# Third batch tile's x0 operands by matmul, batches of 1, 1, 1, 1, 2 and 2 tiles, and gathers that wait for weight loads

## The chip, the cores and the metric

The kernel runs on the 8 cores of one Trainium2 chip. Each core works alone on 64 of the 512 rows of the batch; nothing is exchanged. The metric is the device time in microseconds of the slowest core. Three executions of the kernel before took 183.42, 183.46 and 196.03 us; the median is 183.46.

## The reference

For each of 512 samples, 64 ids each pick one row of 16 numbers out of a table of their own (`e = stack([tbl_f[ids[:, f]] ...])`, shape 512 x 64 x 16). On it a compressed interaction network of three layers of 128 units is run. With `x0 = e` and `x` the layer's input (first `x0` itself), a layer is

```python
z = jnp.einsum('bhd,bfd->bhfd', x, x0).reshape(B, h * f, d)
x = jnp.einsum('oc,bcd->bod', W, z) + b[None, :, None]
outs.append(x.sum(axis=2))
```

The three sums, 3 x 128 per sample, and 16 dense features go through a small net: 400 to 512 and 512 to 256 with relu, then 256 to 1. All is float32.

## The kernel before

**Tiles.** A core's 64 samples times 16 embedding dimensions are 1024 columns, cut into 8 tiles of 128 columns (8 samples). `emb` holds the gathered rows. Each of the 32 gathers (line 307, an indirect DMA issued by POOL) fetches 128 table rows, so a tile takes four of them.

**Batches.** Layer 1 works on batches of tiles, `BATCHES` (line 44): tile 0, tile 1, tiles 2 and 3, tiles 4 and 5, tiles 6 and 7. For each batch four units of products are formed on DVE (`form`, lines 412 to 436): `z` is a field's row times a shifted set of other rows. PE multiplies each unit's four 128-row slices by layer 1's weights into the bank `acc` (`layer1_unit`, line 706), and one more pair of matmuls adds the squares (line 711). ACT and DVE then take `acc` out as `x1_hi` and `x1_lo` (lines 561 and 448).

**Two ways to lay out x0.** `form` needs the embeddings in two layouts, `xs` (shifted by 8, 16, 24, 32 fields) and `pair` (rotated by the unit's number). For batches below `SELECTED` = 2, PE makes both with 0/1 matrices: `select_shifts` and `select_pairs`, 16 small matmuls each (line 649) into PSUM. `xs` is copied out by ACT and DVE, one half each (lines 556 and 441); `pair` is read by `form` from PSUM. For the other batches SP stores the gathered rows to DRAM three times over (`store_x0`, line 268) and loads them back in both layouts (`load_x0`, lines 275 and 279). SP does this batch after batch behind the eight loads of W1, and waits first for all gathers of the batch.

**Layer 2.** For each tile, 16 quads of four fields follow (`layer2_quad`): three 128x512 matmuls into one of five PSUM banks (lines 732, 733, 736: W1 and x1 are split in a high and a low part). A bank is consumed either by DVE, which multiplies by x0 and adds (line 472), or by ACT, which multiplies only (line 582), and POOL then adds ACT's products up (line 354). W1 comes in eight pieces of 512 KB. ACT rounds a piece (line 539), and DVE or POOL subtracts to get the low part (lines 409 and 315). Quads 2k and 2k+1 of tile 0 need piece k. Layer 3 goes by gram matrices, `gram_of` (line 749).

**What sets the order.** All is written out by hand. PE, DVE and ACT walk over the same list of places (tile, quad). Dictionaries say what else is done at a place: `UNIT_AT` and `FORM_AT` (layer 1 of a later batch), `SHIFTS_AT` and `PAIRS_AT` (the layout by matmul), `TURN_AT` (`turn_x0`: x0 transposed for the multiplications of layer 2, line 692), `GRAM_AT`. So layer 1 of tiles 2 and 3 is done within tile 1, that of tiles 4 and 5 within tile 3. Each engine runs its own list in order.

**POOL's list and the head.** POOL issues gathers 0 to 15, splits W1's piece 4, issues gathers 16 to 18, splits piece 6, and then interleaves its additions of tiles 0, 1 and 2 with the gathers 19 to 22, 23 to 27 and 28 to 31 (`LATE_GATHERS`, line 71). Gather 23 is the last that batch (4, 6) needs. In the head, ACT rounds pieces 0, 1 and 2 before it takes `x1_hi` of tile 0:

```python
            for k in range(3):
                round_w1(k)
            act.wait_ge(small_in, 48)
            take_x1_hi(0)
```

The products of tile 0 need the two halves of W0's pairs (`w0_in[0]`, `w0_in[1]`, 1 MB each), which SP loads ahead of W1; the second half is issued when the first gather has landed.

Of the kernel before, what the change touches and what calls it, by code (L numbers as in the profile page):

```python
# [31 lines left out]
HALVES = 2  # L32
GATHERS = CORE_B // HALVES
TILE_GATHERS = TILE_B // HALVES
# [6 lines left out]
PAIR_SHIFT = 8  # L41
REPEATS = 3
SEL_W = REPEATS * FIELDS
BATCHES = ((0, 1), (1, 2), (2, 4), (4, 6), (6, 8))
Z_COLS = max(end - first for first, end in BATCHES) * P
Z_SLOTS = 4


SELECTED = 2
SKIP = BATCHES[SELECTED - 1][1] * P  # L50


# [14 lines left out]
PIECE_COLS = FIELDS * HID // W1_PIECES  # L67
PIECE_QUADS = QUADS // W1_PIECES

W1_GPSIMD = {16: (4,), 19: (6,)}  # L70
LATE_GATHERS = {0: (19, 23), 1: (23, 28), 2: (28, GATHERS)}

# [4 lines left out]
SPLIT_AT = {(0, 3): 3, (0, 6): 5, (0, 12): 7}  # L77
UNIT_AT = {(0, 8): (1, 0), (0, 9): (1, 1), (0, 10): (1, 2), (0, 12): (1, 3),
# [3 lines left out]
FORM_AT = {(0, 4): (1, 0), (0, 5): (1, 1), (0, 6): (1, 2), (0, 9): (1, 3),  # L82
# [3 lines left out]
TURN_AT = {(0, 13): 1, (1, 6): 2, (3, 4): 3, (5, 0): 4}  # L86
SHIFTS_AT, PAIRS_AT = {(0, 1): 1}, {(0, 3): 1}
BLOCKS_AT = {0: (0, 1), 1: (2,), 3: (3,), 5: (4,)}
GRAM_AT = {(2, 4): 0, (3, 4): 1, (4, 0): 2} | {(T + 1, 13): T for T in range(3, TILES - 2)}


# [11 lines left out]
def batch_of(tile):  # L103
    return next(g for g, (_, end) in enumerate(BATCHES) if tile < end)

# [7 lines left out]
def adds_before(tile):  # L113

    return owned("A", tile, 0) + tile


def build(nc, ids, tables, dense, w0a, w0b, w0sq, w1, w2, bias, bias1, wt1, wt1d, bt1, wt2, bt2, wt3, sel, mask, fold, out):
    x0_scratch = nc.dram_tensor("x0_scratch", (SEL_W, ROWS), F32, kind="Internal").ap()

    with ExitStack() as ctx:
# [3 lines left out]
        def ps(name, shape):  # L125
            return ctx.enter_context(nc.psum_tensor(name, shape, F32))

        def sem(name):
            return ctx.enter_context(nc.semaphore(name))

        def sb_twice(name, other, shape):

            with nc.sbuf_tensor(other, shape, F32) as whole:
# [56 lines left out]
        y_ps = ps("y", [P, Y_BANKS, QUAD_COLS])  # L190
        y = [y_ps[:, n, :] for n in range(Y_BANKS)]
        acc = ps("acc", [P, QUAD_COLS])
        gram_banks = ps("gram_ps", [P, ROW_GROUPS, QUAD_COLS])
        gram_ps = [gram_banks[:, r, :] for r in range(ROW_GROUPS)]
# [2 lines left out]

        half = P // HALVES
        xs_ps = [[banks[:, h, 0:UNIT * half].rearrange("p (k n) -> p k n", n=half) for h in range(HALVES)]
                 for banks in (y_ps, gram_banks)]  # L200
        pair_ps = [banks[:, :, 0:UNITS * half].rearrange("p h (m n) -> p h m n", n=half)
                   for banks in (y_ps[:, HALVES:2 * HALVES, :], gram_banks)]
        fill_ps = y[4]
        turned_ps = [gram_ps[1], gram_ps[0], gram_ps[0], acc, acc]

        early_bank, *top1_banks = [y[(TILES * QUADS + n) % Y_BANKS] for n in range(1 + TOP1 // P)]
        top1_ps = [bank[:, 0:CORE_B] for bank in top1_banks]
# [5 lines left out]
        w0_in = [sem(f"w0_in_{h}") for h in range(2)]  # L213
        w0sq_in = sem("w0sq_in")
        w1_in = [sem(f"w1_in_{k}") for k in range(W1_PIECES)]
# [3 lines left out]
        first_gathered = sem("first_gathered")  # L219
        gathered = [sem(f"gathered_{g}") for g in range(len(BATCHES))]  # L220
        x0_stored, x0_loaded = ([None] * SELECTED + [sem(f"x0_{s}_{g}") for g in range(SELECTED, len(BATCHES))]
                                for s in ("stored", "loaded"))
# [20 lines left out]
        def _(sp):  # L243
# [10 lines left out]
            def load_w1(k):  # L254
                cols = slice(k * PIECE_COLS, (k + 1) * PIECE_COLS)
                sp.dma_start(w1_whole[:, cols], w1[:, cols]).then_inc(w1_in[k], 16)

            def store_x0(g):

                first, end = BATCHES[g]  # L260
                width = (end - first) * P
                sp.wait_ge(gathered[g], 16 * (end - first) * TILE_GATHERS)
                for h in range(HALVES):
                    src = emb[h * FIELDS:(h + 1) * FIELDS, first * HALF_TILE:end * HALF_TILE]
                    src = src.rearrange("p (r n) -> p r n", r=1)
                    dst = bass.AP(x0_scratch.tensor, first * P + h * width // 2,
                                  [[ROWS, FIELDS], [FIELDS * ROWS, REPEATS], [1, width // 2]])
                    sp.dma_start(dst, src.to_broadcast([FIELDS, REPEATS, width // 2])).then_inc(x0_stored[g], 16)
# [16 lines left out]
            for k in range(W1_PIECES):  # L285
                load_w1(k)
            for g in range(SELECTED, len(BATCHES)):
                store_x0(g)
# [14 lines left out]
        def _(pool):  # L303
            def gather(first, end):

                for n in range(first, end):
                    pool.indirect_dma_start(  # L307
                        out=emb[:, n * EMBED:(n + 1) * EMBED], out_offset=None, in_=tables,
                        in_offset=bass.IndirectOffsetOnAxis(ap=rows[:, n:n + 1], axis=0),
                    ).then_inc(gathered[batch_of(n // TILE_GATHERS)] if n else first_gathered, 16)  # L310

            def split_w1(k):
                cols = slice(k * PIECE_COLS, (k + 1) * PIECE_COLS)
                pool.wait_ge(w1_rounded, k + 1)
                pool.tensor_tensor(w1_lo[:, cols], w1_whole[:, cols], w1_hi[:, cols].bitcast(F32),  # L315
                                   ALU.subtract).then_inc(w1_split[k], 1)
# [11 lines left out]
                    mask_b.to_broadcast(shape), ALU.mult).then_inc(blocks_ready, 1)  # L328

            pool.wait_ge(rows_ready, 1)  # L330
            done = 0
            for gathers, pieces in W1_GPSIMD.items():
                gather(done, gathers)
                done = gathers
                for k in pieces:
                    split_w1(k)
# [3 lines left out]
            for T in range(TILES):  # L340
                par = T % 2
                first, step, mine = owned("A", T, 0), adds_before(T), OWNERS[T].count("A")
                next_gather, end_gather = LATE_GATHERS.get(T, (0, 0))

# [13 lines left out]
                gather(next_gather, end_gather)  # L358
                for g in BLOCKS_AT.get(T, ()):
                    form_blocks(g)  # L360
# [19 lines left out]
        def _(dve):  # L380
# [31 lines left out]
            def form(g, m):  # L412
# [4 lines left out]
                cols = slice(first * P, end * P)  # L417
                if g < SELECTED:
                    dve.wait_ge(xs_copied, HALVES * (g + 1))
# [115 lines left out]
        def _(act):  # L535
# [5 lines left out]
            def square(g):  # L541

                first, end = BATCHES[g]
                width = (end - first) * P
                if g < SELECTED:
                    act.wait_ge(xs_copied, HALVES * (g + 1))
# [60 lines left out]
            for T in range(TILES):  # L607

                act.wait_ge(x0t_ready, batch_of(T) + 1)
                for q in range(QUADS):  # L610
                    if (T, q) in SHIFTS_AT:
                        copy_shifts(SHIFTS_AT[T, q])
                    if (T, q) in TURN_AT:
                        take_x0t(TURN_AT[T, q])
                    if (T, q) in ROUND_AT:
# [28 lines left out]
        def _(pe):  # L644
# [30 lines left out]
            def turn_x0(g):  # L675
                first, end = BATCHES[g]

                if g < SELECTED:
                    pe.wait_ge(xs_copied, HALVES * (g + 1))
# [107 lines left out]
            for T in range(TILES):  # L787
                for q in range(QUADS):
                    if (T, q) in SHIFTS_AT:
                        select_shifts(SHIFTS_AT[T, q])  # L790
                    if (T, q) in PAIRS_AT:
                        select_pairs(PAIRS_AT[T, q])
                    if (T, q) in TURN_AT:
                        turn_x0(TURN_AT[T, q])
                    if (T, q) in UNIT_AT:
# [117 lines left out]
```

## Time and profile before

| | |
|---|---|
| median of three runs | 183.46 us |
| profiled execution, device time | 183.23 us |
| its span on the slowest core (core 7) | 181.4 us |
| spans of cores 0 to 7 | 172.8, 176.6, 174.4, 177.5, 173.3, 180.2, 181.0, 181.4 us |
| busy on core 7: PE, DVE, ACT, POOL | 160.6, 122.8, 85.6, 129.7 us |

A span runs from a core's first instruction to its last; 1.8 us of the device time lie outside the slowest one. An engine's busy time is an average over stages: the kernel has a head (loads, layer 1 of the first tile), eight tiles of layer 2 with other work between, and a tail (the end of layer 3 and the net). Rows of a timeline say when an instruction started, how long it took, and in brackets how long its engine had been idle and what ended that.

### The profile page before, as it was taken

What the parts mean: (1) busy time and instruction counts of PE and PEld (TensorE: products, weight loads), DVE (VectorE), ACT (ScalarE), POOL (GpSimd) and SP (SyncE); (2) the same over time, 40 slices, a digit from 0 to 9 for tenths busy, and PEclk for the clock granted to TensorE, in tenths of its full rate; (3) what the DMA queues carried; (4) which work ended last, traced back from release to release, by engine and by line L of the source; (5) the groups of instructions that cost most, each with busy time, mean ns of one, the idle gap of its engine ahead of it and who ended that gap; (6) DMA issues with size and microseconds to landing.
All of it is one profiled execution on the core that took longest, in us unless ns stands there. A gap on an engine that the chain in (4) does not pass through costs nothing.

```text
span 181.4 us, 3028 instructions; the slowest of 8 cores (172.8 to 181.4 us)
## 1 busy us (share of the span) xinstructions
PE 160.6 (88%) x988; PEld 127.8 (70%) x988; DVE 122.8 (68%) x353; ACT 85.6 (47%) x263; POOL 129.7 (71%) x113
## 2 busy tenths in 40 slices
PE   0970198999989999993999999999999999999995
PEld 0440196797758887881788878778887878887994
DVE  1130396898999978885597487789757976788101
ACT  2010424897443236854443457575346867752211
POOL 1788730589999999999999898839936987974000
PEclk9996579999999999999699888999999988899999
DMA  4859995375000002754018897000009950000000
GB/s 55 227 131 308 264 323 190 93 114 54 3 4 5 0 0 49 114 80 52 2 45 128 113 220 217 27 0 0 2 7 303 260 192 0 0 2 5 4 4 0
DMA packets 9314, 16.30 MB, mean 90 GB/s; under 512 B 2114, under 2 KB 7234, under 8 KB 9042
## 3 DMA queue, kind: packets, MB, share of 16 engines
q1 hardware_dynamic: 7698, 15.71, 34.5%
q0 software_dynamic: 1024, 0.26, 3.3%
q10 hardware_dynamic: 576, 0.13, 0.4%
q8 instruction: 8, 0.13, 0.3%
q14 instruction: 8, 0.07, 0.1%
HBM read 15.51 MB, written 0.59 MB: 89 GB/s over the span
## 4 chain that ended last, share of the span: by engine, by line
PE 58%; POOL 18%; DMA 12%; issue 8%; ACT 2%; SPq 1%; DVE 0%; POOLq 0%; ACTq 0%
PE y L732 12%; PE y L733 11%; PE acc L706 11%; PE y L736 11%; DMA pair<-x_scratch 7%; POOL emb L307 7%; POOL acc_p L354 5%; POOL w_lo L315 3%; PE gram_ps L749 3%; DMA emb<-in_tables,rows 3%; PE y L764 2%; PE acc L764 2%; DMA x_scratch<-emb 1%; POOL acc_p L365 1%; DMA ids_info<-in_ids 1%
## 5 line engine op out<-in xcount | busy, mean ns | idle before, releaser
L472 DVE SCALAR_TENSOR_TENSOR acc_v<-y,x0t,acc_v 128x128 f32<-128x128 f32 x264 | 73.1, 342 | 18.3 <-PE y L736 17.9
L582 ACT ACTIVATE prod<-y,x0t 128x128 f32<-128x128 f32 x216 | 61.7, 371 | 43.7 <-PE y L736 39.0
L354 POOL TENSOR_TENSOR acc_p<-acc_p,prod 128x512 f32<-128x512 f32 x38 | 52.1, 1371 | 10.7 <-ACT prod L582 8.2
L732 PE MATMUL y<-w_hi,x_hi 128*128 128x512 f32 x128 | 56.3, 440 | 0.4 <-DVE w_lo L409 0.3
L733 PE MATMUL y<-w_lo,x_hi 128*128 128x512 f32 x128 | 52.2, 407 | 0.0
L736 PE MATMUL y<-w_hi,x_lo 128*128 128x512 f32 x128 | 52.0, 406 | 0.0
L307 POOL DMA_INDIRECT emb<-in_tables,rows x32 | 34.6, 1082 | 10.5 <-issue 5.2
L706 PE MATMUL acc<-z,w_sb 128*128 128x256 f32 (+1 forms) x160 | 32.6, 352 | 9.6 <-issue 8.8
L706 PEld LDWEIGHTS acc<-z,w_sb 128*128 128x128 f32 x160 | 27.5, 203 | 13.2 <-issue 9.8
L732 PEld LDWEIGHTS y<-w_hi,x_hi 128*128 128x128 f32 x128 | 25.3, 198 | 8.7 <-issue 2.8
L736 PEld LDWEIGHTS y<-w_hi,x_lo 128*128 128x128 f32 x128 | 25.4, 198 | 5.8
L733 PEld LDWEIGHTS y<-w_lo,x_hi 128*128 128x128 f32 x128 | 25.5, 199 | 4.8
L434 DVE TENSOR_TENSOR z<-pair,xs 128x1024 f32<-128x1024 f32 x12 | 19.5, 1623 | 2.3 <-DMA pair<-x_scratch 2.3
L365 POOL TENSOR_TENSOR acc_p<-acc_p,acc_v 128x512 f32<-128x512 f32 x7 | 10.9, 1553 | 2.9 <-DVE acc_v L472 2.8
L539 ACT ACTIVATE w_hi<-w_whole 128x1024 fp32r<-128x1024 f32 x8 | 8.6, 1076 | 7.8 <-issue 7.6
L315 POOL TENSOR_TENSOR w_lo<-w_whole,w_hi 128x1024 fp32r<-128x1024 f32 x2 | 5.4, 2722 | 9.4 <-ACT w_hi L539 9.4
L590 ACT ACTIVATE gram<-gram_ps 128x260 f32<-128x260 f32 x15 | 8.4, 671 | 7.7 <-PE gram_ps L749 7.7
L354 POOL TENSOR_TENSOR acc_p<-prod 128x512 f32<-128x512 f32 x8 | 11.1, 1391 | 0.6
L755 PE MATMUL y<-sel_sb 128*128 128x512 f32 (+1 forms) x10 | 6.0, 747 | 4.5 <-DMA sel_sb<-in_sel 4.5
L409 DVE TENSOR_TENSOR w_lo<-w_whole,w_hi 128x1024 fp32r<-128x1024 f32 x6 | 8.3, 1405 | 0.4 <-ACT w_hi L539 0.4
L424 DVE TENSOR_TENSOR z<-y,xs 128x512 f32<-128x512 f32 x4 | 2.6, 685 | 7.8 <-issue 7.8
L561 ACT ACTIVATE x_hi<-acc,bias_sb 128x256 fp32r<-128x256 f32 (+1 forms) x5 | 2.2, 432 | 11.5 <-PE acc L711 11.5
(81 smaller groups left out, 106.2 us busy)
## 6 DMA issues: line engine op xcount, KB each, us to landing
w_whole<-in_w SPq DMA_DIRECT2D x8, 512.0 KB, 16.1
w_early<-in_w SPq DMA_DIRECT2D x1, 2048.0 KB, 19.3
z<-in_w SPq DMA_DIRECT2D x1, 2048.0 KB, 10.2
xs<-x_scratch SPq DMA_DIRECT2D x3, 512.0 KB, 6.3
pair<-x_scratch SPq DMA_DIRECT2D x6, 256.0 KB, 11.1
w_sb<-in_w0a SPq DMA_DIRECT2D x2, 512.0 KB
gram<-in_w0b SPq DMA_DIRECT2D x2, 512.0 KB
xs<-in_wt SPq DMA_DIRECT2D x1, 768.0 KB, 11.5
```

The costliest lines, as they stand in the source:

```text
L307: pool.indirect_dma_start(out=emb[:, n * EMBED:(n + 1) * EMBED], out_offset=None, in_=tables, in_offset=bass.IndirectOffsetOnAxis(ap=rows[ ...
L315: pool.tensor_tensor(w1_lo[:, cols], w1_whole[:, cols], w1_hi[:, cols].bitcast(F32), ALU.subtract).then_inc(w1_split[k], 1)
L354: pool.tensor_tensor(acc_p[:], sum_of, prod[:, (first + a) % PRODS], ALU.add).then_inc(added, 1)
L365: pool.tensor_tensor(acc_p[:], acc_p[:], acc_v[:, par], ALU.add).then_inc(added, 1)
L434: dve.tensor_tensor(z[:, n % Z_SLOTS, :, 0:width], operand.rearrange("p (k n) -> p k n", k=1).to_broadcast([P, UNIT, width]), xs[:, :, col ...
L472: op = dve.scalar_tensor_tensor(acc_v[:, par, k, :], y_f, x0t[:, T, f:f + 1], bias1_rows[:, :] if first else acc_v[:, par, k, :], ALU.mult ...
L539: act.activation(w1_hi[:, cols], w1_whole[:, cols], ACT.Copy).then_inc(w1_rounded, 1)
L582: op = act.activation(prod[:, mine % PRODS, k, :], y[n % Y_BANKS][:, k * HID:(k + 1) * HID], ACT.Copy, scale=x0t[:, T, f:f + 1])
L706: mm = pe.matmul(acc[:, 0:width], w0_sb[:, m * UNIT + k, :], z[:, n % Z_SLOTS, k, 0:width], start=m == 0 and k == 0, stop=False)
L732: pe.matmul(bank[:, :], x1_hi[:, cols], w1_hi[:, w], start=True, stop=False)
L733: pe.matmul(bank[:, :], x1_hi[:, cols], w1_lo[:, w], start=False, stop=False)
L736: pe.matmul(bank[:, :], x1_lo[:, cols], w1_hi[:, w], start=False, stop=True).then_inc(y_done, 1)
```

## The change

Batches become (0,1), (1,2), (2,3), (3,4), (4,6), (6,8), and `SELECTED` becomes 3: tile 2's operands are laid out by PE at places (1,1) and (1,3), those of tile 3 go through DRAM alone. Layer 1 of tile 3 moves into tile 2; the places of tiles 4 to 7 stay. On POOL, gathers 6 and 7 wait for the second half of W0, gather n from 8 to 15 waits for W1's piece n - 8; piece 4 is split after gather 13 instead of 15, piece 6 after gather 15 instead of 18, and gathers 16 to 18 move into tile 0's additions.

```diff
-BATCHES = ((0, 1), (1, 2), (2, 4), (4, 6), (6, 8))
+BATCHES = ((0, 1), (1, 2), (2, 3), (3, 4), (4, 6), (6, 8))
-SELECTED = 2
+SELECTED = 3
-W1_GPSIMD = {16: (4,), 19: (6,)}
-LATE_GATHERS = {0: (19, 23), 1: (23, 28), 2: (28, GATHERS)}
+HEAD_GATHERS = 6
+W1_GPSIMD = {14: (4,), 16: (6,)}
+LATE_GATHERS = {0: (16, 23), 1: (23, 28), 2: (28, GATHERS)}
            (1, 7): (2, 0), (1, 9): (2, 1), (1, 11): (2, 2), (1, 13): (2, 3),
-           (3, 6): (3, 0), (3, 8): (3, 1), (3, 10): (3, 2), (3, 12): (3, 3),
-           (5, 4): (4, 0), (5, 6): (4, 1), (5, 8): (4, 2), (5, 11): (4, 3)}
+           (2, 7): (3, 0), (2, 9): (3, 1), (2, 11): (3, 2), (2, 13): (3, 3),
+           (3, 6): (4, 0), (3, 8): (4, 1), (3, 10): (4, 2), (3, 12): (4, 3),
+           (5, 4): (5, 0), (5, 6): (5, 1), (5, 8): (5, 2), (5, 11): (5, 3)}
...
-TURN_AT = {(0, 13): 1, (1, 6): 2, (3, 4): 3, (5, 0): 4}
-SHIFTS_AT, PAIRS_AT = {(0, 1): 1}, {(0, 3): 1}
-BLOCKS_AT = {0: (0, 1), 1: (2,), 3: (3,), 5: (4,)}
+TURN_AT = {(0, 13): 1, (1, 12): 2, (2, 6): 3, (3, 4): 4, (5, 0): 5}
+SHIFTS_AT, PAIRS_AT = {(0, 1): 1, (1, 1): 2}, {(0, 3): 1, (1, 3): 2}
+BLOCKS_AT = {0: (0, 1), 1: (2,), 2: (3,), 3: (4,), 5: (5,)}
...
-        turned_ps = [gram_ps[1], gram_ps[0], gram_ps[0], acc, acc]
+        turned_ps = [gram_ps[1], gram_ps[0], gram_ps[0], acc, acc, acc]
...
             pool.wait_ge(rows_ready, 1)
-            done = 0
+            gather(0, HEAD_GATHERS)
+            pool.wait_ge(w0_in[1], 32)
+            gather(HEAD_GATHERS, 2 * TILE_GATHERS)
+            done = 2 * TILE_GATHERS
             for gathers, pieces in W1_GPSIMD.items():
-                gather(done, gathers)
+                for n in range(done, gathers):
+                    pool.wait_ge(w1_in[n - 2 * TILE_GATHERS], 16)
+                    gather(n, n + 1)
```

`FORM_AT` changes as `UNIT_AT` does: tile 3's products are formed at (2,4), (2,6), (2,8) and (2,10). The layout banks `xs_ps` and `pair_ps` get a third entry, the same banks as for tile 1.

## Rows read from the trace of the kernel before

**Rows 1.** Spans of cores: us, mean granted TensorE clock.

```profile
core 5: 180.2 us, clock 0.959
core 6: 181.0 us, clock 0.940
core 7: 181.4 us, clock 0.931
```

**Rows 2.** Stretches, core 7: length, busy PE, PEld, DVE, ACT, POOL; clock, DMA share, GB/s.

```profile
13.70:28.60 14.90, 5.98 (x36) 5.73 (x36) 5.96 (x9) 3.58 (x5) 8.47 (x9) 0.66 0.99 304
28.60:47.40 18.80, 18.51 (x116) 14.93 (x117) 16.90 (x41) 14.10 (x40) 12.82 (x9) 1.00 0.48 83
47.40:67.80 20.40, 19.59 (x88) 15.78 (x87) 18.63 (x48) 7.41 (x26) 19.19 (x17) 1.00 0.02 3
67.80:79.80 12.00, 12.00 (x54) 9.22 (x53) 9.84 (x37) 9.00 (x30) 11.06 (x11) 1.00 0.51 79
79.80:105.80 26.00, 22.88 (x95) 17.83 (x93) 17.75 (x47) 10.13 (x33) 24.04 (x20) 0.89 0.50 76
```

**Rows 3.** The same columns for tiles 0 and 3 on core 6.

```profile
27.60:51.00 23.40, 21.57 (x116) 16.94 (x117) 19.58 (x41) 14.22 (x40) 14.62 (x11) 0.85 0.44 119
...
83.30:105.40 22.10, 21.29 (x95) 16.82 (x93) 17.83 (x47) 10.17 (x33) 20.55 (x16) 0.95 0.38 58
```

**Rows 4.** Timelines of ACT and PE, core 3, end of the head.

```profile
25.40 1.06 ACT L539 ACTIVATE w_hi<-w_whole 128x1024 fp32r<-128x1024 f32 x1 [1.03 <-DMA w_whole<-in_w]
...
20.51 3.55 PE L706 MATMUL acc<-z,w_sb 128*128 128x128 f32 x16 [4.41 <-DVE z L424]
...
26.76 0.51 PE L732 MATMUL y<-w_hi,x_hi 128*128 128x512 f32 x1 [2.11 <-ACT x_hi L561]
```

**Rows 5.** PE timelines, head: first layer 1 matmuls, core 7, then core 5.

```profile
21.93 5.11 PE L706 MATMUL acc<-z,w_sb 128*128 128x128 f32 x31 [8.25 <-issue]
...
28.45 5.58 PE L706 MATMUL acc<-z,w_sb 128*128 128x128 f32 x32 [14.07 <-DVE z L424]
```

**Rows 6.** PE timeline, core 7, tile 0: layout, a unit, squares, turn.

```profile
29.49 1.11 PE L649 MATMUL gram_ps<-emb,sel_sb 64*128 64x64 f32 x16
30.53 0.50 PE L732 MATMUL y<-w_hi,x_hi 128*128 128x512 f32 x1
...
36.74 1.05 PE L706 MATMUL acc<-z,w_sb 128*128 128x128 f32 x8
37.55 0.48 PE L732 MATMUL y<-w_hi,x_hi 128*128 128x512 f32 x1
...
43.10 0.39 PE L711 MATMUL acc<-z_sq,w0sq_sb 128*128 128x128 f32 x2
...
44.33 0.43 PE L692 MATMUL gram_ps<-sel_sb,xs 64*128 64x64 f32 x2
```

**Rows 7.** Lines 424 and 434 on core 7: duration ns min/median/max, first and last start.

```profile
L424 DVE TENSOR_TENSOR z<-gram_ps,xs x4: 678/683/684, 34.4 to 39.8; 128x512 f32<-128x512 f32 x4
...
L434 DVE TENSOR_TENSOR z<-pair,xs x12: 1254/1362/2607, 51.8 to 128.1; 128x1024 f32<-128x1024 f32 x12
```

**Rows 8.** Chain of waits (gather 23, load): start, us; list of waits; core 7.

```profile
66.73 2.40 DMA emb<-in_tables,rows
...
73.36 12.47 DMA pair<-x_scratch
...
PE acc L692 <- DMA pair<-x_scratch: 3.1, 1, 3.1
```

**Rows 9.** Page: GB/s in 40 slices, DMA queues; timelines of POOL (gather 15), SP.

```profile
GB/s 55 227 131 308 264 323 190 93 114 54 3 4 5 0 0 49 114 80 52 2 45 128 113 220 217 27 0 0 2 7 303 260 192 0 0 2 5 4 4 0
...
q0 software_dynamic: 1024, 0.26, 3.3%
...
23.25 1.08 POOL L307 DMA_INDIRECT emb<-in_tables,rows  x1 [0.27 <-issue]
...
29.41 2.47 SPq L268 DMA_DIRECT2D x_scratch<-emb  x2
```

More of the change, by code:

```diff
@@ L199, in build @@
         xs_ps = [[banks[:, h, 0:UNIT * half].rearrange("p (k n) -> p k n", n=half) for h in range(HALVES)]
-                 for banks in (y_ps, gram_banks)]
+                 for banks in (y_ps, gram_banks, gram_banks)]
         pair_ps = [banks[:, :, 0:UNITS * half].rearrange("p h (m n) -> p h m n", n=half)
-                   for banks in (y_ps[:, HALVES:2 * HALVES, :], gram_banks)]
+                   for banks in (y_ps[:, HALVES:2 * HALVES, :], gram_banks, gram_banks)]
         fill_ps = y[4]
-        turned_ps = [gram_ps[1], gram_ps[0], gram_ps[0], acc, acc]
+        turned_ps = [gram_ps[1], gram_ps[0], gram_ps[0], acc, acc, acc]
         early_bank, *top1_banks = [y[(TILES * QUADS + n) % Y_BANKS] for n in range(1 + TOP1 // P)]
```

5 rows, old and new, of the table FORM_AT are left out of this document.

## The prediction, made before the changed kernel ran

> **What bounds the kernel now.** The spans come first [rows 1]: cores 5, 6 and 7 end within 1.2 us of each other, at different clocks. A gain has to reach all three of them, not only core 7, whose page this is. Next comes the cut of core 7's span into stages [rows 2]. In the head (13.7 to 28.6 us) the DMA engines are busy for 0.99 of the time and PE for 6.0 of 14.9 us. In tile 2, which holds quads and one gram product only, PE is busy for all of 12.0 us: 0.7 us of it is the gram product, so a quad costs PE 11.3 / 16 = 0.71 us. Tile 1 takes 20.4 us with PE at 19.6 and DVE at 18.6 busy; both are nearly full. Tile 3 takes 26.0 us, of which PE is idle for 3.1 us.
>
> Third is the head in detail. On core 3 ACT waits for a piece of W1 until 25.4 us, rounds it, and only then takes x1_hi; PE's first quad follows at 26.76, after a wait for just that [rows 4]. That piece is number 2, as the program's order has it. So where nothing else is late, tile 0 starts about 1.4 us after W1's piece 2 has landed, and the earlier wait of PE for the products of tile 0 costs nothing by itself. Cores 7 and 5 are exceptions: there PE's first layer-1 matmuls start after 8.25 and 14.07 us of idling [rows 5]. On core 7 tile 0 then follows layer 1 at once and takes 18.8 us at full clock, while on core 6 it starts 1 us earlier and takes 23.4 us at a mean clock of 0.85 [rows 2, 3]. The long wait and the slow clock thus replace each other to a good part: 28.6 + 18.8 = 47.4 against 27.6 + 23.4 = 51.0 for the start of tile 1.
>
> Last, the load of tiles 4 and 5. Gather 23 is issued at 66.7 us, the load through DRAM takes 12.5 us from 73.4, and PE waits 3.1 us for it at the turn of tile 3 [rows 8]. On core 6, PE is idle for 22.1 - 21.3 = 0.8 us in tile 3 [rows 3], which I take to be the same wait.
>
> **The change, part by part.**
>
> *Tile 1.* Layer 1 of two tiles becomes that of one. Added on PE are 32 small matmuls in two groups. One group takes from 29.49 to the next quad at 30.53, 1.04 us [rows 6], so 2.1 us. A unit of 128 columns takes from 36.74 to 37.55, 0.81 us [rows 6], and four take 3.25. The squares and the turn are at most 0.4 us each, by the busy times of those rows [rows 6]. Tile 1 on PE: 11.3 + 2.1 + 3.25 + 0.8 = 17.4 us. DVE loses four products of 1024 columns from SBUF, 1.25 to 2.6 us each, and gets four of 512 columns with one operand in PSUM at 0.68 us [rows 7], and a copy of 256 columns that I put at no more than one of these. With four at about 1.75 us (7.0) replaced by 3.4 us, its 18.6 become 15.0, below PE's 17.4. ACT's half of the copy lies beside it: ACT is busy for 7.4 of 20.4 us. If this slack of DVE were gone, the copies would hold up the second group of matmuls. I take 17.4 us: 3.0 less than now.
>
> *Tile 2.* It gets the units, squares and turn of tile 3: 12.0 + 3.25 + 0.8 = 16.05 us. A new wait comes in here: the turn at (2,6) goes into `acc`, and the unit one quad later must wait until ACT has taken it out, behind a gram copy and a scaling. I allow 0.45 us (bounds: none, if ACT is early; 1.4 us, two quads, if it lags by as much). Products of 512 columns from SBUF cost half of line 434's range, 0.63 to 1.3 us [rows 7]; four of them and DVE's 9.8 us stay under 16. Tile 3's operands have some 25 us to come through DRAM. I take 16.5 us, 4.5 more than now.
>
> A rule of the Trainium skill speaks against these four products: by "SBUF — State Buffer", section SBUF: two separate sides, a DVE operation with two SBUF inputs and a GpSimd operation that reads SBUF lock the shared port pair for a whole instruction, and the other fully blocks. The trace bears it out in kind: line 434's longest product is 1.35 us longer than its shortest [rows 7]. By the rule the delay does not shrink with the width; with POOL busy for 11.1 of tile 2's 12.0 us, four products of 0.63 + 1.35 us and 9.8 make DVE 17.7 us, and the time would be 1.2 us above mine.
>
> Together tiles 1 and 2 take 33.9 instead of 32.4 us: **+1.5 us** on every core. The columns that PE multiplies stay the same; what is new is the layout, 2.1 us, and what comes back is tile 1's waiting for DVE.
>
> *POOL.* Gather 23 stays behind the first addition of tile 1. Up to there the number of additions is unchanged; three gathers move behind the split of piece 6, and two move behind that of piece 4, which costs 2 x 1.2 us. DVE's long two-operand products leave tile 1, beside which POOL's additions now run slower. I set these against each other and leave gather 23 at 66.7 us (bounds: 2.4 us later, 1.5 us earlier). The new waits come ahead of the splits: POOL idles there until ACT's rounding anyway.
>
> *The load.* The turn of tiles 4 and 5 on core 7 comes 1.5 us later, so 1.6 of the 3.1 us of waiting remain; on core 6 none. SP issues as many transfers as before, and tile 3's store waits behind nothing that is needed soon.
>
> *The head.* Gathers 8 to 10 instead of 8 to 15 are issued by the time piece 2 lands. By the page, 32 gathers take 3.3% of all engines' span, 6.0 us [rows 9], 0.19 us each: five fewer are worth up to 0.95 us. Some had not run by then, so I take **-0.5 us** (bounds: 0 and 1.0) for cores where piece 2 decides. On core 7 layer 1 decides, and I leave it as it is.
>
> *Sum against the profiled execution, 183.23 us, of which 181.4 are core 7's span.* Core 7: 181.4 + 1.5 - 1.6 (its wait falls from 3.1 to 1.6) = 181.3, rounded with core 5's 180.2 + 1.5 - 0.5 = 181.2 and core 6's 181.0 + 1.5 - 0.8 - 0.5 = 181.2. The slowest core ends at 181.3 us; with the 1.83 us outside, **183.1 us**. The profiled execution lies 0.2 us below the median of 183.46, so this is no change.
>
> **The rivals.**
>
> *Faster: tile 0 gets its full clock on every core.* If the second half of W0 lands earlier, PE's idle time before tile 0 is cut up differently; cores with 23.4 us at a clock of 0.85 would take 18.8 as core 7 does [rows 2, 3]. Core 6 would gain 4.6 us. Core 7 would have to lose its 8.25 us of waiting too and start where core 3 does, at 26.8 less 0.5; tile 1 then starts at 45.1 instead of 47.4. With its load's wait gone as well the slowest is core 7 at 181.3 - 2.3 - 1.6 = 177.4, or **179.2** us of device time. For it: three of the slow cores lose their time in the head. Against it: PE now finishes layer 1 earlier and idles longer until piece 2, and idling is what stands ahead of the low clock (0.66 in the head of core 7).
>
> *Slower: the spaced gathers land too late.* PE's layout of tile 1's operands at (0,1) needs gathers 6 and 7, which now start only when W0 is in, and then travel beside W1. On core 3 the second half of layer 1 starts at 20.5 [rows 4], with an addition and a product on DVE between, so W0 is in by about 19. At 1.3 us a gather, gather 7 is issued by 21.6. Gather 15 was issued by 24.3 us, and SP, idle until then, could store its batch only at 29.4, 5.1 us later [rows 9]. So gather 7 would land at 26.7, and PE gets to (0,1) at 26.8 + 1.3 = 28.1. That is close, and the forecast takes no wait. If it lands only when W1 does, at about 31 by the rate in the slices [rows 9], PE loses some 3 us on core 3 and, getting there at 26.5, 4.6 us on a core that is earlier, and falls to the low clock again; 181.3 + 4.6 is 185.9, with the 1.83 and half a microsecond of clock 188.2. It decides from a landing later than 28 us on. I name **188**.
>
> The Trainium skill has the rule for this: by "DMA: Bandwidth & Descriptors", section Queues, rings and completion order, the semaphore increment of a transfer is a strongly ordered write, which lands only after every earlier write of that DMA engine, across its queues. The 5.1 us of gather 15 agree with it, beside 2.4 us for gather 23 with no load under way [rows 8].
>
> *The layout is not hidden.* Selection, copy, selection and product form one chain through PE, ACT and DVE. If tile 1 stays at 20.4 us, tiles 1 and 2 take 36.9, 4.5 more: the load's wait vanishes altogether, 181.4 + 4.5 - 3.1 = 182.8 on core 7, but core 5 ends at 184.2, **186.0** us in all.
>
> That the waits of rows 5 end earlier is no rival of its own: core 6 starts tile 0 a microsecond before core 7, at 27.6, and ends only 0.4 us before it [rows 1, 3].
>
> **How the numbers follow.** The forecast, 183.1, gets 0.47, the rival with the layout in the open 0.13, the faster one 0.22, the slower one 0.18. About 2% is what a measurement of this kernel can tell from no change: 179.8 and 187.1 us. So faster 0.22, same 0.60, slower 0.18. The bounds of the parts (+0.95 and -0.45 for the wait on ACT, -0.5 and +0.5 in the head, the load's wait from 0 to 4) put the forecast's own range at 181 to 185.5. The range for 8 in 10 reaches to both outer rivals: 178.5 to 188.
>
> **What would show it.** Tile 1 from 20.4 to about 17.4 us, tile 2 from 12.0 to about 16.5; two groups of line 649's matmuls in tile 1 with no idling before the second; DVE's products of tile 2 at 0.68 us; PE's wait at the turn of tile 3 shorter or gone; tile 0's start still 1.4 us behind piece 2 and no idling of PE at (0,1). Wrong would be: a wait of PE for the gathers in tile 0, tile 0 under 20 us on core 6, tile 1 still near 20 us, or a load of tiles 4 and 5 that comes later than now by more than PE does.

## The result, and the profile after

The changed kernel takes 181.15 us in the median against 183.63 us for the kernel before on the same chip; the ratio is 0.987, with a 95% interval of 0.984 to 0.990. That is a small gain, within 2%. (The medians are over all executions; the ratios, here and below, leave out those in which one die stood behind the other at a low clock or the time lay over 1.5% above the fastest of its kernel, such as 200.6 and 184.04 us.) The profiled execution takes 180.93 us, its slowest core 179.1.

The spans of the changed kernel's cores, to be read beside [rows 1]:

```profile
core 3: 179.1 us, clock 0.971
...
core 5: 175.0 us, clock 0.980
core 6: 174.9 us, clock 0.980
core 7: 177.8 us, clock 0.968
```

The three cores that set the time before ended 5.2, 6.1 and 3.6 us earlier. Core 3, which took 177.5 us, got 1.6 us slower and is now the slowest. So the gain is no shorter path. The late cores lost their delays, and the path that every core walks got longer.

The longer path is in the cut by stages. These are tiles 0 to 3 of the changed kernel on core 3: length, then busy PE, PEld, DVE, ACT, POOL; clock, DMA share, GB/s:

```profile
27.40:51.10 23.70, 21.44 (x116) 16.81 (x117) 19.73 (x41) 14.28 (x40) 16.49 (x13) 0.86 0.31 91
51.10:69.10 18.00, 18.00 (x117) 14.75 (x116) 14.59 (x49) 7.54 (x27) 16.72 (x18) 1.00 0.03 3
69.10:85.80 16.70, 16.56 (x89) 13.20 (x89) 12.90 (x43) 9.68 (x34) 15.35 (x15) 1.00 0.43 66
85.80:106.30 20.50, 20.50 (x95) 16.26 (x94) 16.70 (x45) 9.93 (x33) 19.18 (x16) 1.00 0.45 87
```

Tile 1 takes 18.0 and tile 2 16.7 us, on all eight cores alike; tile 1 is now bound by PE alone (busy 18.00 of 18.00). Together they take 34.7 us instead of 32.4 [rows 2]. From the start of tile 1 to the end of its span every core now takes 127.9 to 128.8 us. Before it was 125.6 us on a core without long waits in that part (core 4: 173.3 - 47.7), but 134.0 on core 7.

The head has lost its long waits. PE on core 5, which had idled for 14.07 us ahead of the first layer-1 matmuls [rows 5]: start, us, operation, in brackets the idle time ahead and what ended it:

```profile
13.75 2.02 PE L715 MATMUL acc<-z,w_sb 128*128 128x128 f32 x16 [0.32 <-DVE z L433]
17.20 2.02 PE L715 MATMUL acc<-z,w_sb 128*128 128x128 f32 x16 [1.42 <-DVE z L433]
...
22.64 0.50 PE L741 MATMUL y<-w_hi,x_hi 128*128 128x512 f32 x1 [2.84 <-ACT x_hi L570]
...
24.90 1.97 PE L658 MATMUL gram_ps<-emb,sel_sb 64*128 64x64 f32 x16 [1.03 <-DMA emb<-in_tables,rows]
```

Tile 0 starts at 22.64 there instead of 34.8 us. It then takes 24.4 us, as the clock falls to half (1.2 GHz) at its start: the group of layout matmuls takes 1.97 us instead of 1.11 [rows 6]. So tile 1 starts 6.5 us earlier, at 47.1 instead of 53.6.

What the 14 us were a wait for can be read from the kernel before. PE, then DVE, on core 5 ("remote": the profile does not tell what ended the wait):

```profile
12.67 1.09 PE L649 MATMUL y<-emb,sel_pair_sb 64*128 64x64 f32 x16
...
27.62 1.29 DVE L424 TENSOR_TENSOR z<-y,xs 128x512 f32<-128x512 f32 x2 [9.19 <-remote]
28.82 1.21 DVE L404 TENSOR_TENSOR w_sb<-w_sb,gram 128x1024 f32<-128x1024 f32 x1
```

DVE's first product (line 424) waits for PE's layout of tile 0 and its copy, and for no weights; W0's second half (line 404) is added up behind it, without a wait. The profile has the layout's last matmul done at 13.76 us, yet the product starts at 27.62. So the wait was for a late signal from PE to DVE, not for late weights. On the seven cores with such a wait, in three profiles with gathers unspaced, the product starts 8.0 to 14.3 us behind the layout; on the 32 cores of the four profiles with gathers spaced and no fills, 0.1 to 0.4 us. Why the signal is late is not shown.

The last of the four lines of core 5 further up is a new wait, 1.03 us for gathers 6 and 7. On core 6 it is longest. PE there:

```profile
24.82 1.97 PE L658 MATMUL gram_ps<-emb,sel_sb 64*128 64x64 f32 x16 [2.11 <-DMA emb<-in_tables,rows]
```

POOL on core 6, gathers 6 and 7:

```profile
15.63 1.81 POOL L310 DMA_INDIRECT emb<-in_tables,rows  x1 [4.24 <-DMA gram<-in_w0b]
17.75 0.94 POOL L310 DMA_INDIRECT emb<-in_tables,rows  x1 [0.30 <-issue]
```

Gather 6 waits 4.24 us for W0, gather 7 follows at 17.75, and PE gets them 7.1 us after that, where gather 23, with no load under way, took 2.40 [rows 8]. Four cores wait so, for 0.7 to 2.1 us; none of them is the slowest. By the Trainium skill ("DMA: Bandwidth & Descriptors", Queues, rings and completion order) a transfer's semaphore write lands behind the earlier writes of its DMA engine on all queues; the 7.1 us agree with that. No run separates this from a gather whose own packets are slowed by the loads.

### The profile page after: what moved, and what is told of

It is laid out like the page before. It is cut to its first block, busy times and chain, and to the rows that moved or that the text cites. A ratio compares the mean times of both kernels' runs of the same rounds, so it can differ in the third digit from the quotient of the medians.

```text
span 179.1 us, 3180 instructions; the slowest of 8 cores (173.4 to 179.1 us)
## 1 busy us (share of the span) xinstructions
PE 162.6 (91%) x1054; PEld 128.7 (72%) x1054; DVE 124.0 (69%) x360; ACT 86.3 (48%) x267; POOL 129.5 (72%) x114
## 4 chain that ended last, share of the span: by engine, by line
PE 79%; DMA 7%; issue 6%; DVE 4%; SPq 2%; ACT 1%
PE y L741 18%; PE y L745 16%; PE y L742 16%; PE acc L715 13%; DMA w_whole<-in_w 7%; DVE w_lo L418 3%; PE gram_ps L758 3%; PE gram_ps L658 3%; PE y L773 2%; PE acc L773 2%; DVE acc_v L481 1%; PE gram_ps L844 1%; PE acc L701 1%; PE acc L720 1%; SPq L259 1%
## 5 line engine op out<-in xcount | busy, mean ns | idle before, releaser
L481 DVE SCALAR_TENSOR_TENSOR acc_v<-y,x0t,acc_v 128x128 f32<-128x128 f32 x264 | 73.1, 343 | 19.4 <-PE y L745 18.9
L742 PE MATMUL y<-w_lo,x_hi 128*128 128x512 f32 x128 | 51.1, 399 | 0.0
L310 POOL DMA_INDIRECT emb<-in_tables,rows x32 | 35.8, 1119 | 18.4 <-DMA gram<-in_w0b 6.5
L715 PE MATMUL acc<-z,w_sb 128*128 128x128 f32 (+1 forms) x192 | 33.4, 321 | 4.7 <-DVE z L433 4.5
L715 PEld LDWEIGHTS acc<-z,w_sb 128*128 128x128 f32 x192 | 29.7, 201 | 8.6 <-DVE w_sb L413 4.4
L443 DVE TENSOR_TENSOR z<-pair,xs 128x1024 f32<-128x1024 f32 (+1 forms) x12 | 14.8, 1235 | 0.0
L548 ACT ACTIVATE w_hi<-w_whole 128x1024 fp32r<-128x1024 f32 x8 | 8.5, 1068 | 10.6 <-DMA w_whole<-in_w 10.5
L418 DVE TENSOR_TENSOR w_lo<-w_whole,w_hi 128x1024 fp32r<-128x1024 f32 x6 | 11.2, 1867 | 2.4 <-ACT w_hi L548 2.4
L764 PE MATMUL y<-sel_sb 128*128 128x512 f32 (+1 forms) x10 | 7.2, 880 | 4.4 <-DMA sel_sb<-in_sel 4.4
L374 POOL TENSOR_TENSOR acc_p<-acc_p,acc_v 128x512 f32<-128x512 f32 x7 | 9.0, 1283 | 0.4 <-DVE acc_v L481 0.3
L413 DVE TENSOR_TENSOR w_sb<-w_sb,gram 128x1024 f32<-128x1024 f32 x2 | 2.5, 1225 | 9.3 <-DMA gram<-in_w0b 9.3
L764 PEld LDWEIGHTS y<-sel_sb 128*128 128x128 f32 x10 | 2.8, 302 | 7.5 <-DMA sel_sb<-in_sel 4.4
```

The costliest lines, as they stand in the source:

```text
L310: pool.indirect_dma_start(out=emb[:, n * EMBED:(n + 1) * EMBED], out_offset=None, in_=tables, in_offset=bass.IndirectOffsetOnAxis(ap=rows[ ...
L374: pool.tensor_tensor(acc_p[:], acc_p[:], acc_v[:, par], ALU.add).then_inc(added, 1)
L418: dve.tensor_tensor(w1_lo[:, cols], w1_whole[:, cols], w1_hi[:, cols].bitcast(F32), ALU.subtract).then_inc(w1_split[k], 1)
L443: dve.tensor_tensor(z[:, n % Z_SLOTS, :, 0:width], operand.rearrange("p (k n) -> p k n", k=1).to_broadcast([P, UNIT, width]), xs[:, :, col ...
L481: op = dve.scalar_tensor_tensor(acc_v[:, par, k, :], y_f, x0t[:, T, f:f + 1], bias1_rows[:, :] if first else acc_v[:, par, k, :], ALU.mult ...
L715: mm = pe.matmul(acc[:, 0:width], w0_sb[:, m * UNIT + k, :], z[:, n % Z_SLOTS, k, 0:width], start=m == 0 and k == 0, stop=False)
```

## Experiments: the two halves of the change

My theory after the traces: spacing the gathers removes the long waits of the head; the new groups, with the layout by TensorE, cost 2.3 us and remove the waits for loads. The rival gave the gain to the groups alone, by way of the clock.

**The spacing alone.** The kernel before with POOL's new order:

```diff
-W1_GPSIMD = {16: (4,), 19: (6,)}
-LATE_GATHERS = {0: (19, 23), 1: (23, 28), 2: (28, GATHERS)}
+HEAD_GATHERS = 6
+W1_GPSIMD = {14: (4,), 16: (6,)}
+LATE_GATHERS = {0: (16, 23), 1: (23, 28), 2: (28, GATHERS)}
...
-                gather(done, gathers)
+                for n in range(done, gathers):
+                    pool.wait_ge(w1_in[n - 2 * TILE_GATHERS], 16)
+                    gather(n, n + 1)
```

> The batches, the layout and the places of the kernel before; only POOL's gathers are spaced. Theory 1, the spacing carries the gain and the groups cost: the first layer-1 matmul starts at 13.6 to 15.1 us on every core as in the changed kernel, the waits of 8.25 and 14.07 us stay away, tile 0 starts at 21.7 to 27.4 us, tiles 1 and 2 take 20.4 + 12.0 = 32.4 us instead of 34.7, and the time is 2.3 us less than the changed kernel's minus what the load of tiles 4 and 5 gives back (a wait of up to 3 us at the turn of tile 3): 179 to 181 us. Theory 2, the groups carry the gain, because they spread the small matmuls and so keep the clock granted in full: the stretches at 0.81 come back in tiles 4 and 6 or so, about 5 us on a core, and the time is 183 us or more.

Measured: 182.42, 184.75, 187.0 and 198.53 us; the ratio, without the last two, is 1.014 (1.001 to 1.026). The kernel before scattered as much on that chip, mostly from 179.63 to 188.84 us, so this shows no gain rather than a loss. Theory 1 missed the time; theory 2 has it about right, but not its reason, as no core shows 0.81. The head did what theory 1 says: no wait over 4.3 us in layer 1 of tile 0, and tile 1 starts at 43.9 to 49.8 us, earlier than in the changed kernel. But tile 1 takes 21.7 to 27.2 us. Core 3, tiles 1 and 2 by stage:

```profile
46.90:74.00 27.10, 22.31 (x87) 17.68 (x86) 21.57 (x48) 7.46 (x26) 25.30 (x23) 0.87 0.27 43
74.00:86.00 12.00, 12.00 (x53) 9.23 (x52) 9.86 (x37) 9.04 (x30) 11.01 (x11) 1.00 0.69 105
```

Its list of waits (us in total, times, longest) has this one in tile 1:

```profile
PE gram_ps L699 <- DMA pair<-x_scratch: 3.9, 1, 3.9
```

And its SP queue, the store and the loads of tiles 2 and 3:

```profile
41.42 1.30 SPq L269 DMA_DIRECT2D x_scratch<-emb  x2
44.54 0.40 SPq L276 DMA_DIRECT2D xs<-x_scratch  x1
44.98 1.24 SPq L280 DMA_DIRECT2D pair<-x_scratch  x2
```

Tiles 2 and 3 as one batch need gathers 8 to 15. POOL issues the last of them at 38.36 us here, behind the split of piece 4, and at 23.25 before [rows 9]. So the store goes out at 41.42 us instead of 30.18 on this core (29.41 on core 7 [rows 9]), and PE waits 3.9 us for the load, after which the clock falls to half for 6.8 us. In the profile of before no wait of PE in tile 1 is over 0.9 us. So spacing by itself turns one wait into another; it needs operands of tile 2 that do not come through DRAM behind gather 15.

**The groups alone.** The changed kernel with POOL's order of before:

```diff
-HEAD_GATHERS = 6
-W1_GPSIMD = {14: (4,), 16: (6,)}
-LATE_GATHERS = {0: (16, 23), 1: (23, 28), 2: (28, GATHERS)}
+W1_GPSIMD = {16: (4,), 19: (6,)}
+LATE_GATHERS = {0: (19, 23), 1: (23, 28), 2: (28, GATHERS)}
```

> The batches, the layout and the places of the changed kernel, with POOL's gathers as in the kernel before. Theory 1: the long waits of PE in layer 1 of tile 0 (8 and 14 us) come back on some cores, W1's piece 2 lands later by 1 us or more there, tiles 1 and 2 take 34.7 us, and the time is 184 to 186 us, above the kernel before. Theory 2: no stretch at 0.81 on any core, and the time is 181 to 182 us, at the changed kernel's.

Measured: 183.55 us, 0.999 of the kernel before (0.994 to 1.005); a little under the 184 to 186 of theory 1, and over the 181 to 182 of theory 2. No core shows 0.81, and it gained nothing. PE in the head of core 5, the slowest with 181.8 us:

```profile
28.14 6.15 PE L708 MATMUL acc<-z,w_sb 128*128 128x128 f32 x32 [14.42 <-DVE z L426]
```

Tiles 1 to 3 on that core:

```profile
53.90:71.90 18.00, 18.00 (x118) 14.75 (x117) 14.69 (x50) 7.45 (x27) 16.78 (x17) 1.00 0.03 2
71.90:88.60 16.70, 16.56 (x90) 13.20 (x89) 15.45 (x44) 9.66 (x33) 15.34 (x15) 1.00 0.50 74
88.60:109.00 20.40, 20.40 (x96) 16.21 (x94) 16.68 (x46) 9.95 (x33) 19.09 (x16) 1.00 0.35 58
```

Three cores have waits of 10.6 to 14.4 us in the head, and the latest tile 1 starts at 53.9. After that the core takes 127.9 us, as in the changed kernel. Neither half gains alone. Together the latest start of tile 1 is 51.1 and what follows is 128.0: that is the result.

**Tile 2 through DRAM again**, all else as changed:

```diff
-SELECTED = 3
+SELECTED = 2
-SHIFTS_AT, PAIRS_AT = {(0, 1): 1, (1, 1): 2}, {(0, 3): 1, (1, 3): 2}
+SHIFTS_AT, PAIRS_AT = {(0, 1): 1}, {(0, 3): 1}
```

> The changed kernel with tile 2's operands through DRAM again (the group of tile 2 alone stays). If the layout by TensorE lies in the open on PE, tile 1 takes 18.0 - 2.1 = 15.9 us with no wait for the load, and the time falls by about 2 us, to 179. If the load of tile 2 comes later than tile 1's first products need it (SP stores it behind the eight pieces of W1, about 31 us, and such a load takes 12 us, so 43 to 47 us against a start of tile 1 at 45 to 51), PE waits 1 to 4 us in tile 1 on the cores that are early, the slowest core gains 0 to 2 us, and DVE's products of 512 columns from SBUF lengthen. If the slowest core ends by its last loads, no change: 181.

Measured: 183.11 us (182.35 to 183.58 in nine of ten executions), about 2 us above the changed kernel, though PE is busy for 1.4 us less in tile 1 (16.56 against 18.00). Core 3, tiles 1 and 3:

```profile
51.50:70.10 18.60, 16.56 (x86) 12.75 (x85) 18.02 (x48) 7.22 (x26) 17.32 (x17) 1.00 0.04 4
...
86.80:108.40 21.60, 20.73 (x95) 16.09 (x93) 17.95 (x45) 9.98 (x33) 20.11 (x17) 1.00 0.30 53
```

DVE's products of 512 columns in tiles 1 and 2 of this kernel on core 3, by line and shape (busy us, mean ns):

```profile
L443 DVE TENSOR_TENSOR z<-pair,xs 128x512 f32<-128x512 f32 x8 | 12.1, 1516 | 0.0
```

The same view of the changed kernel, core 3, where tile 2 has the first kind and tile 1 the second:

```profile
L443 DVE TENSOR_TENSOR z<-pair,xs 128x512 f32<-128x512 f32 x4 | 2.8, 709 | 0.0
L433 DVE TENSOR_TENSOR z<-gram_ps,xs 128x512 f32<-128x512 f32 x4 | 2.7, 681 | 0.0
```

The load was in time on this core: no wait of PE names it in tile 1; PE idles there for 1.9 us, ahead of units of layer 1, for DVE's products. With both operands in SBUF the eight take 1.52 us in the mean (those of tile 1 1.72), with one in PSUM 0.68. What makes the difference is POOL's additions. An addition on POOL and a product on DVE in this kernel, then in the changed one, core 3, tile 1:

```profile
55.65 1.28 POOL L363 TENSOR_TENSOR acc_p<-acc_p,prod 128x512 f32<-128x512 f32 x1
55.91 1.58 DVE L443 TENSOR_TENSOR z<-pair,xs 128x512 f32<-128x512 f32 x1
...
60.08 1.31 POOL L363 TENSOR_TENSOR acc_p<-acc_p,prod 128x512 f32<-128x512 f32 x1
60.88 0.68 DVE L433 TENSOR_TENSOR z<-gram_ps,xs 128x512 f32<-128x512 f32 x1
```

The product from SBUF ends at 57.49, 0.56 us behind the addition; the one with an operand in PSUM takes its 0.68 beside an addition. So the layout on PE pays for itself here, by taking DVE's products out of the way of POOL's additions. Tile 3 adds 1.1 us; PE waits for DVE's products there too, 0.9 us in one wait.

**Gathers 6 and 7 ahead of W0:**

```diff
-            gather(0, HEAD_GATHERS)
-            pool.wait_ge(w0_in[1], 32)
-            gather(HEAD_GATHERS, 2 * TILE_GATHERS)
+            gather(0, 2 * TILE_GATHERS)
```

> The changed kernel with gathers 6 and 7 issued behind gather 5, without the wait for W0's second half; gathers 8 to 15 stay spaced. If the gain of the head comes from the gathers 8 to 15 staying out of the way of W0, the first layer-1 matmul stays at 13.6 to 15.5 us, the waits of 0.7 to 2.1 us at place (0,1) for gathers 6 and 7 are gone on cores 0, 5, 6 and 7, and the time is the same or up to 0.5 us less, 180.5 to 181. If it is the two gathers 6 and 7 that delay W0, layer 1 starts 1 us or more later on some cores and the time rises by about 1 us, to 182.

Measured: 180.63 us (180.1 to 180.99), 0.984 of the kernel before (0.976 to 0.991). The waits at (0,1) are gone; PE's first half of layer 1 starts later on four cores, after 2.7 to 3.0 us of idling. It is no more than half a microsecond from the changed kernel. Its trace held something else: on three cores tile 0 took 18.1 us at the full clock. The first quad on core 6, then on core 3:

```profile
24.01 0.50 PE L738 MATMUL y<-w_hi,x_hi 128*128 128x512 f32 x1 [0.63 <-ACT x_hi L567]
...
27.51 0.50 PE L738 MATMUL y<-w_hi,x_hi 128*128 128x512 f32 x1 [2.31 <-ACT x_hi L567]
```

Tile 0 on the same two cores, in the cut by stages:

```profile
24.00:42.10 18.10, 18.09 (x117) 14.96 (x118) 15.87 (x41) 14.09 (x40) 15.19 (x11) 1.00 0.41 124
...
27.50:50.20 22.70, 22.69 (x116) 18.56 (x117) 18.04 (x41) 14.05 (x40) 14.66 (x11) 0.77 0.29 84
```

## Experiments: what repeats, and the clock of tile 0

**Both kernels again.**

> The kernel before once more, for its profile. Two things of its first profile are asked for: PE's waits of 8 and 14 us in layer 1 of tile 0, and the stretches in tiles 4 and 6 with a granted clock of 0.81. If both belong to the kernel, at least one core has a wait over 8 us again and starts tile 1 at 53 us or later, and some cores show 0.81. If the 0.81 belonged to that execution, it is not there, and a core without waits takes 125.6 us from the start of tile 1 to its end, as core 4 did.

> The changed kernel once more, beside the two kernels with fills on the same chip. Every core takes 127.9 us from the start of tile 1 to its end, and the latest core starts tile 1 at 50 to 51 us: 180.7 to 181.5 us of device time.

The kernel before took 182.95 us in the profiled execution, its slowest core 181.2; seven others on that chip took 182.94 to 190.51. The waits are there, on cores 1 and 3 this time, and core 5 waited 3.8 us for the load of tiles 4 and 5. PE on core 3:

```profile
28.18 6.73 PE L706 MATMUL acc<-z,w_sb 128*128 128x128 f32 x32 [14.51 <-DVE z L424]
```

The list of waits of core 5:

```profile
PE acc L692 <- DMA pair<-x_scratch: 3.8, 1, 3.8
```

No core shows 0.81. Those stretches, which made core 7 of the first profile later still, belonged to that execution. Which cores wait differs between executions; two or three of eight did in each profile. With unspaced gathers, 7 of 24 cores in three profiles waited 8.3 to 14.5 us in layer 1 of tile 0; with spaced ones and no fills (below), none of 32 in four profiles waited over 4.84 us, and with gathers 6 and 7 early none of eight over 5.98.

The changed kernel took 181.22 us (180.73 to 182.74), ratio 0.984 (0.975 to 0.993). Its slowest core was another one: core 0 started tile 1 at 47.5, yet waited 2.2 us for the load of tiles 4 and 5 and lost its clock for 6.8 us there. So "127.9 us on every core" failed on that core: it took 133.4. The load wait is not gone; two profiles of before have waits of 3.1, 3.8 and 1.6 us for it, two of the changed kernel 2.2 and 0.9, too few to call it rarer.

**Fills.** In the profiles so far tile 0 took 18.1 to 18.9 us where no stretch of it ran at half clock, and 19.6 to 25.2 elsewhere; all 16 cores in the two profiles of the changed kernel belong to the latter. I put matmuls whose result nobody reads where PE waits:

```diff
             for m in range(UNITS):
+                if m == UNITS // 2:
+                    for n in range(10):
+                        fill(QUAD)
                 pe.wait_ge(w0_summed, 1 + m // 2)
...
             turn_x0(0)
+            for n in range(8):
+                fill(QUAD)
```

> The changed kernel with matmuls whose result nobody reads on PE: 10 of 128x512 between the two halves of tile 0's layer 1 and 8 ahead of the first quad of layer 2, where PE waited 1.4 to 4.5 and 0.8 to 4.9 us. If the low clock in tile 0 (0.5 for 3.6 to 12 us on every core) follows from these waits, tile 0 goes from 20.6 to 25 us towards 18 to 19, the latest start of tile 1 from 51.1 to 46 to 48 us, and the time falls to 176 to 178 us. If the clock falls for another reason, or the waits inside tile 0 for W1 (2.4 to 6.1 us) are what matters, tile 0 stays at 21 to 25 us and the time is 181 to 183, the fills adding up to 2 us where a wait was shorter than they are.

> The same fills in the kernel whose gathers 6 and 7 don't wait for W0. There three cores kept the full clock in tile 0 (18.1 us) after a wait of 0.6 to 1.1 us ahead of the first quad, and five that had waited 2.3 to 4.5 us did not (22.3 to 23.7 us). If that wait decides, all eight take 18 to 19 us now, tile 1 starts at 46 us at the latest, and the time is 175 to 177 us. If not, it stays at 180 to 181.

Measured: 186.67 us (1.017 of the kernel before; 1.004 to 1.031) and 188.23 us (1.022; 1.009 to 1.034). My sizes were wrong: a fill takes two passes, so ten took 8.75 us. PE on core 3 of the first:

```profile
15.56 8.75 PE L764 MATMUL y<-sel_sb 128*128 128x512 f32 x20
...
26.61 7.13 PE L764 MATMUL y<-sel_sb 128*128 128x512 f32 x16
```

Tile 0 there:

```profile
33.20:51.60 18.40, 18.40 (x119) 15.01 (x118) 14.29 (x38) 13.10 (x39) 12.39 (x8) 1.00 0.12 20
```

Tile 0 starts 6 us late on this core, 9 in the mean of the eight, but takes 18.4 us at a clock of 1.00 on all eight cores, in both kernels. The clock can be held; the question is with how little. Smaller fills, written as above with 3 and 2, or with 2 ahead of the first quad alone:

> The changed kernel with fewer matmuls whose result nobody reads: 3 of 128x512 between the halves of tile 0's layer 1 and 2 ahead of the first quad. One takes two passes, 0.88 us at the full clock (10 took 8.75 us), so 2.6 and 1.8 us, where PE waited 1.4 to 4.5 and 0.8 to 4.9. Theory 1, the low clock in tile 0 follows from PE's waits ahead of it: tile 0 starts at most 1 us later than in the changed kernel (22 to 28 us), takes 18 to 20 us on most cores instead of 20.6 to 25, the latest start of tile 1 goes from 51 to 46 to 48, and the time falls to 176 to 178.5 us. Theory 2, it was only the late start (33 us and more, when all of W1 is in) that gave tile 0 the full clock with the long fills: tile 0 stays at 22 to 24 us and the time at 181 to 182.

> The same with the 2 matmuls ahead of the first quad alone. If the wait ahead of the first quad decides the clock of tile 0, as with fills at both places, 176 to 178.5 us. If the wait between the halves of layer 1 (up to 4.5 us) does, the low clock stays on the cores with a wait over 2.5 us there, tile 0 takes 22 to 24 us on them, and the time is 180.5 to 181.5.

> The same 3 and 2 matmuls in the kernel whose gathers 6 and 7 don't wait for W0. Theory 1: tile 0 at 18 to 19 us on most cores, the latest start of tile 1 at 46 to 47, 176 to 178 us. Theory 2: 180 to 181.5. If this kernel's earlier gathers were worth the 0.5 us by which it stood below the changed kernel, it ends that much below the first of these three.

> The kernel whose gathers 6 and 7 don't wait for W0, with 2 matmuls ahead of the first quad and none between the halves of layer 1. If the matmuls between the halves only shifted the low clock into tile 0, they are what cost the difference between 178.0 and 180.0 us in the changed kernel, and this one stands 1.5 to 2.5 us below its sibling with 3 and 2 (180.5): 178 to 179 us, with tile 0 at 18 to 20.5 us on every core. If the 178.0 was chance of four executions, it stands at 180 to 181 with tile 0 over 22 us on some cores.

Measured: 180.02 us with 3 and 2 (0.988; 0.978 to 0.999), and 177.96 us with 2 ahead of the quad alone (176.64 to 179.88; 0.979, with a wide interval of 0.951 to 1.007, as the kernel before scattered from 181 to 189 us in that hour). In the kernel with gathers 6 and 7 early: 180.46 us (0.989; 0.984 to 0.995) and 178.88 us (176.27 to 180.14; 0.966; 0.954 to 0.978). Head and tile 0 of core 2 with 2 fills alone:

```profile
13.00:28.20 15.20, 8.82 (x55) 7.32 (x54) 6.61 (x9) 4.03 (x8) 5.67 (x5) 0.78 0.92 240
28.20:47.00 18.80, 18.49 (x119) 15.04 (x117) 15.97 (x41) 14.09 (x40) 15.15 (x11) 1.00 0.33 98
```

With 3 and 2, the same core:

```profile
13.00:27.80 14.80, 10.78 (x67) 7.09 (x64) 6.71 (x10) 4.16 (x8) 6.28 (x5) 1.00 0.98 263
27.80:50.50 22.70, 22.69 (x116) 18.55 (x117) 18.04 (x41) 14.05 (x40) 14.67 (x11) 0.77 0.34 90
```

With 2 alone, PE idled 6.06 us in the head, the clock fell there (0.78), and tile 0 had all of it. With 3 and 2, the head kept the full clock, and it fell in tile 0. Cores with no stretch at half clock in tile 0: none of 16 in the two profiles of the changed kernel, 3 of 8 with the early gathers, 9 of 16 with 3 and 2, 14 of 16 with 2 alone. So the theory held for the fill at the quad. The fill between the halves, which I had added as help, probably did harm: with it the time was 2.1 us longer on the same chip, but single executions overlap (178.35 to 181.84 against 176.64 to 179.88 us). Why a head kept busy is followed by a fall in tile 0 was not settled.

The executions with 2 fills (176.3 to 180.1) lie below every one of the changed kernel (180.65 and more), though the two were not run side by side on one chip. Against the kernel before on their own chip the gain is clear of noise only in the kernel with gathers 6 and 7 early (0.954 to 0.978).

## Why the prediction was right or wrong

**The class and the range held; the number came out 2 us too high.** The forecast was 183.1 us, the profiled execution took 180.93. That it came so near is in part luck. Cores 5, 6 and 7, forecast at 181.2 to 181.3 us, ended at 175.0, 174.9 and 177.8. What kept the time up is core 3, at 179.1, which the forecast did not name and which its terms put at 178.5 (177.5 + 1.5 - 0.5). (In the sum, core 7's wait falls from 3.1 to 1.6 us and 1.6 is taken off; it is 1.5.)

- *Tile 1, 17.4 forecast, 18.0 measured; tile 2, 16.5 forecast, 16.7 measured.* The mechanism was right, a term was mis-sized: tiles 1 and 2 cost 2.3 us, not 1.5. PE in tile 1, then in tile 2, of the changed kernel on core 3:

```profile
51.93 1.11 PE L658 MATMUL gram_ps<-emb,sel_sb 64*128 64x64 f32 x16
52.97 0.50 PE L741 MATMUL y<-w_hi,x_hi 128*128 128x512 f32 x1
53.31 0.39 PE L742 MATMUL y<-w_lo,x_hi 128*128 128x512 f32 x1
53.54 0.39 PE L745 MATMUL y<-w_hi,x_lo 128*128 128x512 f32 x1
...
75.20 0.40 PE L745 MATMUL y<-w_hi,x_lo 128*128 128x512 f32 x1
75.73 1.13 PE L715 MATMUL acc<-z,w_sb 128*128 128x128 f32 x8
```

  Within a quad a matmul follows another after 0.23 us, but after a group of small ones the first takes 0.34 us (52.97 to 53.31). I counted up to the next quad's start and left out this 0.1 us at each of the interruptions, here seven. The second group had no idling ahead of it. The last pair is the place in tile 2 where I expected a wait for ACT: 0.53 us instead of 0.23, so 0.3 us where I allowed 0.45.

- *The products formed in tile 2.* The Trainium skill's rule ("SBUF — State Buffer", SBUF: two separate sides) would have made DVE 17.7 us in tile 2. The traces agree with the rule where it strikes: a product from SBUF that begins while an addition runs on POOL ends 0.56 to 0.68 us behind it. But in tile 2 the products took 0.71 us in the mean on core 3, 0.87 on cores 0 and 2, and DVE was busy for 12.9: most began beside a gather of POOL's and were free of the delay, which no term of the forecast had foreseen. On core 7 of the kernel with gathers 6 and 7 early three of the four took 1.75 to 2.41 us, and tile 2 took 17.0 us instead of 16.7. So the delay came there, but cost 0.3 us and not 1.2.

- *POOL and the load.* I left gather 23 where it was; on core 7 it is (66.55 against 66.73 us). But relative to PE it moved from 19.3 to 16.6 us behind the start of tile 1, as POOL's additions there went from 1.56 to 1.30 us in the mean. Line 354 in tile 1 of core 7, kernel before (busy us, mean ns):

```profile
L354 POOL TENSOR_TENSOR acc_p<-acc_p,prod 128x512 f32<-128x512 f32 x6 | 9.3, 1558 | 0.3
```

Line 363 there, changed kernel, up to gather 23:

```profile
L363 POOL TENSOR_TENSOR acc_p<-acc_p,prod 128x512 f32<-128x512 f32 x5 | 6.5, 1295 | 0.1
```

  With PE 2.3 us later as well, core 7's wait of 3.1 us went altogether, not by half.

- *The head: the step that failed.* I gave core 7 nothing and core 5 half a microsecond, and wrote that the end of the waits of rows 5 was no rival of its own, because a slow clock replaces them. It does in part, and yet core 5 started tile 1 6.5 us earlier. Setting core 6 beside core 7, I missed that core 5's wait, 14 us, was longer than any loss of clock. It alone set a floor: 53.6 us plus 127.9 is 181.5 us, and with the groups alone it did (181.8).

- *The clock of cores 6 and 7.* The sum starts from their spans of 181.0 and 181.4 us, as if all in them came back. Behind the start of tile 1 core 6 took 130.0 us, core 4 took 125.6; 0.8 of these 4.4 us is idle time in tile 3 [rows 3], and most of the rest goes with the granted clock of 0.81, which no other profile shows. So part of what these two cores gained is not the change's.

- *The rivals.* Tile 0 at the full clock did not come by itself, as forecast; two fills brought it. That rival's condition, W0 in earlier, is not what held cores 5 and 7: they waited for a signal. The gathers did land too late on four cores, up to 2.1 us, three of them cores that started tile 0 early. The layout was hidden from all but PE.

## What to carry to other kernels

On eight cores the time is the latest core's, and chance picks which one that is. Ask of each core's delay whether it is in every profile on some core, and price its removal against the next latest core, not against its own span. Two changes can each be worth nothing and still be worth something together: here the new groups took away the wait for a load that the spacing made, and their longer path was paid for by the head's long waits, which only the spacing removed.

## What was not expected of the hardware

- A product of 128x512 on DVE with one operand in PSUM took 0.67 to 0.69 us in every profile, beside an addition on POOL too; with both in SBUF the same size took 0.67 to 2.43 us. In all 140 cases in which it began while an addition of two operands ran on POOL, it ended 0.56 to 0.68 us behind that; the 145 that met none took 0.67 to 0.73.
- Where PE waited 8 us and more in the head, the signal from PE to DVE was late, not the weights.
- Two fills of 0.9 us ahead of tile 0 went with about 3 us less; with three more ahead of them 2 us of that were gone.
- A granted clock of 0.81 stood in one profiled execution of before, on six cores, and in none of the thirteen others.
